# Chunk loads later, eps and low halves on GpSimd, weight sets prepared one by one

### What does this kernel compute?

```python
def layer0(z):                      # z: [i, j, c]
    zn = layer_norm(z, ln_w, ln_b)
    a = (zn @ W_ap + b_ap) * sigmoid(zn @ W_ag + b_ag) * mask
    b = (zn @ W_bp + b_bp) * sigmoid(zn @ W_bg + b_bg) * mask
    return z + einsum('ikc,kjc->ijc', a, b) @ W_z + b_z

def layer1(z):
    x = layer_norm(z, ln1_w, ln1_b)
    left  = sigmoid(x @ left1)  * (x @ left2)
    right = sigmoid(x @ right1) * (x @ right2)
    p = layer_norm(einsum('sre,kre->ske', left, right), ln2_w, ln2_b)
    return z + (einsum('rse,ez->srz', p, out_w)) * sigmoid(x @ gate)

out = layer1(layer0(x))
```

### What was edited?

- The loads of chunks 2 and 3 of the ring are issued in the same tick as those of chunks 0 and 1, and no longer as soon as their quadrant is stored.
- For the steps that don't use Newton, GpSimd adds eps itself, right before the power.
- GpSimd forms the low halves of the last 16 x steps; VectorE formed them.
- The first weight set's six loads are issued by ScalarE's queue, and no more by SyncE's; ScalarE then runs one sigmoid on one element, and issues only three of its ten other loads. SyncE takes the remaining seven at tick 1. The first set's low half is taken at tick 3 instead of 2.
- The four other sets are prepared at ticks 5, 8, 11 and 14, each on its own through all engines, with semaphores of their own; the masks are transposed at tick 18. The normalised even steps go to PSUM from step 19 on instead of 14.

```diff
-OTHERS_AT = 7
+OTHERS_AT = 5
+ACT_LOADS = 3
+OTHERS_GAP = 3
+OTHERS_DONE = OTHERS_AT + 4 * OTHERS_GAP
...
 def load_tick(n):
     stored = TICK_OF[("store", "step", STEPS * (source_of(n) + 1) - 1)]
-    if n < DIRECT + 2:
+    if n < DIRECT + CHUNK_RING:
         return max(stored, TICK_OF[("store", "step", Z_LATE - 1)])
-    if n < DIRECT + CHUNK_RING:
-        return stored
...
 def low_on_pool(m):
-    return m < X_BASE and m % 2 == 1
+    return m < X_BASE and m % 2 == 1 or X_BASE + 3 * STEPS <= m < P_BASE
...
-        NORMED_P = OTHERS_AT + 7
+        NORMED_P = OTHERS_DONE + 2
...
+        sp_loads, act_loads = act_loads[ACT_LOADS:], act_loads[:ACT_LOADS]
...
-            for dst, src in first_loads:
-                sp.dma_start(dst, src).then_inc(first_loaded, 16)
...
                 if t == 1:
-                    for dst, src in loads:
+                    for dst, src in loads + sp_loads:
                         sp.dma_start(dst, src).then_inc(loaded, 16)
...
             def root(m):        # gpsimd
                 if m - 2 >= X_BASE:
                     pool.wait_ge(normed, after(m - 2))
+                pool.wait_ge(stats_done, after(m))
+                g.tensor_tensor(var[:, m % 2], stats[:, m % 4, :, 2], c_eps[:, :], ALU.add).then_inc(var_done, 1)
                 pool.wait_ge(var_done, after(m - X_BASE))
...
+            for dst, src in first_loads:        # scalar
+                act.dma_start(dst, src).then_inc(first_loaded, 16)
+            act.wait_ge(idents, 3)
+            a.activation(sig[0:1, 0, 0, 0:1], ident[0:1, 0:1], ACT.Sigmoid)
             for dst, src in act_loads:
                 act.dma_start(dst, src).then_inc(loaded, 16)
-            act.wait_ge(idents, 3)
...
-                for n in OTHER_SETS:
-                    last = a.activation(scaled_w[n], raw[n], ACT.Copy, scale=norm_w[sets[n][5]])
-                last.then_inc(prep_a, 1)
+                a.activation(scaled_w[n], raw[n], ACT.Copy, scale=norm_w[sets[n][5]]).then_inc(scaled_a, 1)
...
-                if t == OTHERS_AT:
-                    prepare_others()
-                if t == OTHERS_AT + 2:
-                    keep_others()
-                if t == OTHERS_AT + 4:
+                for i in range(len(OTHER_SETS)):
+                    if t == OTHERS_AT + OTHERS_GAP * i:
+                        prepare_other(i)
+                    if t == OTHERS_AT + OTHERS_GAP * i + 2:
+                        keep_other(i)
+                if t == OTHERS_DONE + 2:
                     keep_masks()
...
-            def variance(m):        # vector
-                h = m % 2
-                dve.wait_ge(stats_done, after(m))
-                dve.wait_ge(rooted, after(m - X_BASE - 2))
-                v.tensor_tensor(var[:, h], stats[:, m % 4, :, 2], c_eps[:, :], ALU.add).then_inc(var_done, 1)
...
                 for m in due("low", t, "x"):
-                    low(m)
-                if t == 2:
+                    if not low_on_pool(m):
+                        low(m)
+                if t == 3:
                     keep_first()
-                if t == OTHERS_AT + 2:
-                    keep_others()
+                for i in range(len(OTHER_SETS)):
+                    if t == OTHERS_AT + OTHERS_GAP * i + 3:
+                        keep_other(i)
...
+            def prepare_other(i):        # tensor
+                pe.wait_ge(scaled_a, i + 1)
+                if i == 0:
+                    pe.wait_ge(loaded, LOADED)
+                else:
+                    pe.wait_ge(ready, 1 + i)
+                prepare(OTHER_SETS[i]).then_inc(prep_pe, 1)
```

More of the change, by code:

```diff
@@ L98 @@
               col=4, store=5, project=4, gates=5, make=6)
-X_LAGS = dict(turn=0, turn_out=0, mix=1, load=1, add=2, keep=3, stats=3, variance=3, root=3, centre=4,
+X_LAGS = dict(turn=0, turn_out=0, mix=1, load=1, add=2, keep=3, stats=3, root=3, centre=4,
               norm=4, high=4, low=5, turn_x=6, xt=6, store=7, project=0, gates=0, make=1)
-P_LAGS = dict(stats=0, variance=0, root=0, centre=0, norm=1, turn=1, turn_out=2, mix=2, spread=-1,
+P_LAGS = dict(stats=0, root=0, centre=0, norm=1, turn=1, turn_out=2, mix=2, spread=-1,
               gate=1, gate_out=3, scale=3, load=3, residual=4, store=5, gate_load=-3, project=0, gates=1, make=1)
@@ L110 @@
     "x in contraction": X_LAGS,
-    "x every other tick": dict(X_LAGS, stats=4, variance=4, root=4, centre=5, norm=5, high=5, low=6,
+    "x every other tick": dict(X_LAGS, stats=4, root=4, centre=5, norm=5, high=5, low=6,
                                turn_x=7, xt=7, store=8),
@@ L412, in triangle_layers @@
         prep_p, prep_a, prep_pe = sem("prep_p"), sem("prep_a"), sem("prep_pe")
+        scaled_a, kept_a, masks_turned = sem("scaled_a"), sem("kept_a"), sem("masks_turned")
         ready = sem("ready")
@@ L555, in triangle_layers @@
         loads_diag += [(w_pairs[h:P:2, h * C:(h + 1) * C], W_z) for h in range(2)]
+        sp_loads, act_loads = act_loads[ACT_LOADS:], act_loads[:ACT_LOADS]
         FIRST_LOADED = 16 * len(first_loads)
-        LOADED = 16 * (len(loads) + len(act_loads) + len(loads_diag))
+        LOADED = 16 * (len(loads) + len(act_loads) + len(sp_loads) + len(loads_diag))
         def by_group(columns):
@@ L719, in _ @@
             g = nc.gpsimd
-            for s in (centred_p, low_p, summed, rooted):
+            for s in (centred_p, low_p, summed, var_done, rooted):
                 pool.sem_inc(s, START)
@@ L749, in _, with prepare_bias @@
             link(last)
[L751 to L760, removed]
+            def prepare_bias(n):
+                if n == 0:
+                    pool.wait_ge(loaded, LOADED)
+                if n % 2 == 0:
+                    link(g.tensor_copy(bz_part[n // 2], bz if n == 0 else bz_rest[n // 2 - 1]))
+                else:
+                    link(g.tensor_tensor(bz_rest[n // 2], bz if n == 1 else bz_rest[0], bz_part[n // 2],
+                                         ALU.subtract))
+                if n == 4:
+                    for i in range(3):
+                        last = g.tensor_copy(bz_rows[32 * i:32 * i + 1, :], bz_part[i][32 * i:32 * i + 1, :])
+                    link(last)
             def mask_operand(n):
@@ L765, in mask_operand @@
                 if n == 0:
-                    pool.wait_ge(prep_a, 5)
+                    pool.wait_ge(masks_turned, 1)
                 if c == 0:
@@ L821, in _ @@
                     add_residual(m)
-                if t == OTHERS_AT + 1:
-                    prepare_bias()
+                if OTHERS_AT <= t < OTHERS_AT + 5:
+                    prepare_bias(t - OTHERS_AT)
                 for m in due("root", t):
@@ L847, in keep_first, with keep_other @@
                 a.activation(sets[FIRST_SET][0][:, 0, :], prep_ps[FIRST_SET], ACT.Copy).then_inc(prep_a, 1)
[L849 to L852, removed]
-                for n in OTHER_SETS:
-                    last = a.activation(scaled_w[n], raw[n], ACT.Copy, scale=norm_w[sets[n][5]])
-                last.then_inc(prep_a, 1)
[L857 to L862, removed]
+            def prepare_other(i):
+                n = OTHER_SETS[i]
+                if i == 0:
+                    act.wait_ge(loaded, LOADED)
+                    a.activation(put_bias[1][:, 0:1], norm_b[1], ACT.Copy)
+                    a.activation(ln2[:, 0:1], ln2[:, 0:1], ACT.Copy, scale=ROOT_C)
+                a.activation(scaled_w[n], raw[n], ACT.Copy, scale=norm_w[sets[n][5]]).then_inc(scaled_a, 1)
+            def keep_other(i):
+                n = OTHER_SETS[i]
+                act.wait_ge(prep_pe, 2 + i)
+                w = C if sets[n][2] is None else 2 * C
+                a.activation(sets[n][0][:, 0, :], prep_ps[n][:, 0:w], ACT.Copy).then_inc(kept_a, 1)
             def keep_masks():
-                act.wait_ge(prep_pe, 3)
+                act.wait_ge(prep_pe, 2 + len(OTHER_SETS))
                 a.activation(mask_ki[:, 0, :], ps_t[:, 0:2, :].rearrange("p a b -> p (a b)"), ACT.Copy)
                 a.activation(mask_ki[:, 1, :], ps_t[:, 2:4, :].rearrange("p a b -> p (a b)"), ACT.Copy
-                             ).then_inc(prep_a, 1)
+                             ).then_inc(masks_turned, 1)
             def gates(h):
@@ L908, in xt_out @@
                 if m == 2 * STEPS:
-                    act.wait_ge(ready, 2)
+                    act.wait_ge(ready, 1 + len(OTHER_SETS))
                 if q in resident:
@@ L1010, in _ @@
             v = nc.vector
-            for s in (stats_done, var_done, rooted_z, centred_v, normed, low_v, made, added, scaled):
+            for s in (stats_done, rooted_z, centred_v, normed, low_v, made, added, scaled):
                 dve.sem_inc(s, START)
@@ L1022, in keep_first, with keep_other @@
                 v.tensor_tensor(w[:, 1, :], prep_ps[FIRST_SET], w[:, 0, :], ALU.subtract).then_inc(ready, 1)
[L1024 to L1033, removed]
+            def keep_other(i):
+                n = OTHER_SETS[i]
```

(29 more changed lines are left out.)

### What did one profiled run look like?

How to read it: one execution, slowest core, us unless ns; L and a number is a source line. 1 busy time by engine, 2 the same in 40 slices (tenths; PEclk the granted TensorE clock), 3 DMA queues, 4 the chain that set the end, 5 groups by cost and what they waited for, 6 DMA issues and landing times.

```text
span 947.8 us, 25568 instructions
## 1 busy us (share of the span) xinstructions
PE 808.2 (85%) x9308; PEld 774.8 (82%) x9308; DVE 729.9 (77%) x2122; ACT 632.4 (67%) x881; POOL 531.8 (56%) x428
## 2 busy tenths in 40 slices
PE   3765555677999899989999999899999999999776
PEld 2654445677999899979999998899999899989775
DVE  6789979787599949992788998619970998078796
ACT  4899979766677547743567676547754776267675
POOL 3548979767266407640764444316760667068776
PEclk9689989999999999999999999999999999999999
DMA  4235665468999539868666779848981895977686
GB/s 123 57 91 151 183 193 168 154 211 314 373 294 335 154 101 289 287 203 328 233 209 202 222 245 332 302 134 251 309 255 47 232 309 184 305 250 234 207 274 200
DMA packets 154451, 211.92 MB, mean 224 GB/s; under 512 B 10712, under 2 KB 92888, under 8 KB 152280
## 3 DMA queue, kind: packets, MB, share of 16 engines
q1 hardware_dynamic: 153464, 210.18, 69.5%
q10 hardware_dynamic: 864, 0.12, 0.1%
HBM read 126.37 MB, written 83.89 MB: 222 GB/s over the span
## 4 chain that ended last, share of the span: by engine, by line
PE 43%; DVE 22%; DMA 12%; issue 10%; ACT 8%; POOL 3%; SPq 1%; DVEq 0%; POOLq 0%; ACTq 0%
PE bank L1364 18%; PE ps_w L1404 7%; DVE stats L1096 7%; DMA xin<-in_x_dram 6%; PE bank L1344 4%; PE bank L1345 4%; PE ps_t L1386 4%; DVE xc L1184 2%; PE ps_x L1415 2%; DMA xin<-x 2%; DMA xt<-xt 2%; DVE rhs L1063 1%; DVE split L1191 1%; DVE ps_t L1184 1%; DVE lhs L1063 1%
## 5 line engine op out<-in xcount | busy, mean ns | idle before, releaser
L778 POOL TENSOR_TENSOR rstd<-var,minus_half 128x8 f32<-128x8 f32 x112 | 192.9, 1722 | 260.9 <-DVE var L1157 260.9
L1364 PE MATMUL bank<-rhs,lhs 128*128 128x128 f32 x1536 | 224.9, 279 | 12.0 <-issue 5.8
L1364 PEld LDWEIGHTS bank<-rhs,lhs 128*128 128x128 f32 x1536 | 197.7, 194 | 13.9 <-issue 8.1
L795 POOL TENSOR_TENSOR xc<-xin,stats 128x504 f32<-128x504 f32 x128 | 139.0, 1086 | 58.4 <-DVE split L1191 53.1
L1415 PE MATMUL ps_x<-ident_b,split 128*128 128x128 bf16 x1024 | 84.1, 229 | 64.2 <-DVE split L1191 41.0
L879 ACT ACTIVATE sig<-bank 128x512 f32<-128x512 f32 x192 | 115.0, 609 | 32.8 <-PE bank L1345 31.7
L1415 PEld LDWEIGHTS ps_x<-ident_b,split 128*128 128x128 bf16 x1024 | 68.1, 103 | 74.4 <-DVE split L1191 46.3
L1096 DVE BATCH_NORM_STATS2 stats<-xin 128x6 f32<-128x128 f32 x512 | 118.8, 283 | 10.5 <-DMA xin<-in_x_dram 10.3
L917 ACT ACTIVATE xt<-ps_x 128x1024 bf16<-128x1024 bf16 x96 | 98.1, 1022 | 41.3 <-PE ps_x L1415 39.3
L1404 PE MATMUL ps_w<-w_out,opair 128*128 128x128 f32 x832 | 114.1, 280 | 11.5 <-ACT opair L901 10.5
L1404 PEld LDWEIGHTS ps_w<-w_out,opair 128*128 128x128 f32 x832 | 105.1, 193 | 15.7 <-ACT opair L901 14.1
(11 more groups left out here) (154 smaller groups left out, 2167.3 us busy)
## 6 DMA issues: line engine op xcount, KB each, us to landing
chunk<-xt SPq DMA_DIRECT2D x80, 512.0 KB, 4.8
xin<-in_x_dram SPq DMA_DIRECT2D x128, 256.0 KB, 3.4
xt<-xt SPq DMA_DIRECT2D x64, 512.0 KB, 5.3
x<-xin SPq DMA_DIRECT2D x64, 256.0 KB, 4.7
xin<-x SPq DMA_DIRECT2D x64, 256.0 KB, 4.9
out_dram<-xin SPq DMA_DIRECT2D x64, 256.0 KB, 4.6
spill<-lhs SPq DMA_DIRECT2D x8, 1024.0 KB, 7.7
chunk<-xcol SPq DMA_DIRECT2D x16, 512.0 KB, 4.9
```

The source lines that it names most:

```text
L778: g.tensor_tensor(rstd[:, m % 2], var[:, m % 2], minus_half[:, :], ALU.pow).then_inc(rooted, 1)
L795: g.tensor_tensor(xc[:, h, :, lo:], src[:, :, lo:], stats[:, m % 4, :, 1:2].broadcast_to([P, COLS, C - lo]), ALU.subtract).then_inc(centre ...
L1364: last = mm(bank[:, n], operand_of(q // 4, "lhs", kh)[:, c, :], operand["rhs"][:, kh, c, :], start=kh == 0, stop=kh == HALVES - 1)
```

### What were the times without the change?

| what | value |
|---|---|
| median of 3 runs | 949.6 us (949.01 to 951.22) |
| profiled execution, its own time | 949.63 us |
| its span | 947.8 us |
| busy: TensorE (PE) | 808.2 us, 85% |
| busy: VectorE (DVE) | 729.9 us, 77% |
| busy: ScalarE (ACT) | 632.4 us, 67% |
| busy: GpSimd (POOL) | 531.8 us, 56% |
| chain that ended last, by engine | PE 43%, DVE 22%, DMA 12%, issue 10%, ACT 8%, POOL 3% |
| DMA over the span | 211.92 MB, mean 224 GB/s |

### Did it help?

Change in run time: -0.77%.

The changed kernel takes 941.3 us (median of 6 runs, 938.28 to 942.69) where the kernel before takes 947.31 us (median of 6 runs, 943.52 to 951.22). The ratio is 0.9923 with a 95% interval of 0.9895 to 0.9952: 7.3 us faster (9.9 to 4.5); the two medians alone lie 6.0 us apart. The profiled run of after took 942.41 us.

What follows compares the result with a forecast made beforehand. Bounds: VectorE's chain with three waits early, TensorE from 250 us, VectorE and TensorE both nearly full in the p stage. Terms 2 + 3 + 1 + 3 + 1 + 2 = 12 us gave 937.6, named 938.5 us; range 932 to 946.

Steps and rivals of the forecast that it cites:

- six terms: Whole kernel: first weights 2, sets 3, chunk loads 1, eps 3 and 1, low halves 2; sum 12 us.
- The three terms for GpSimd's work: Eps in the p stages 3 us, eps where steps drain into a contraction 1 us, low halves 2 us.
- their 1 us: Later chunk loads: remove 4.07 us at 130.85 us, cost 3.3 us at 219 to 232 us; counted 1 us net.
- the term for the first weights: At the start: first weights on ScalarE's queue land about 2 us sooner; counted 2 us.
- 4 us less 1 forecast: Early: sets prepared one by one give back 4 us of VectorE's 4.74 us wait, minus 1 us for PSUM steps.
- the later use of PSUM: Early steps: normalised steps go to PSUM five steps later, charged 1 us against the sets' gain.
- 3 us in the p stages forecast: Two p stages with chunks, 32 steps: eps on GpSimd lightens VectorE, at most 5 us; taken as 3.
- the 1 us forecast for eps where steps drain into a contraction: Where steps drain into a contraction: eps no longer queues behind mask products; 1 us.
- Low halves on GpSimd: 2 us forecast: At 592 to 607 us: TensorE's transposes no longer wait behind an addition whose input is late; 2 us.

Runs made afterwards that it cites:

- the early part alone: Kernel before with first weights on ScalarE's queue, four other sets one by one, masks and PSUM-normalised steps later; 943.29 us, ratio 0.9927.
- GpSimd's share alone: Kernel before with eps and the low halves of the last 16 x steps on GpSimd, nothing else; 947.42 us, ratio 0.9973.
- The three later parts alone: Kernel before with later loads of chunks 2 and 3, eps on GpSimd and low halves of the last x steps on GpSimd; 944.45 us, ratio 0.9948.

### Why was the prediction right, and which of its terms were not?

**The direction and the range held; the sum was too large.** The forecast was 938.5 us, in a range of 932 to 946, from six terms that added to 12 us; measured were 941.3 us and 7.3 us of gain (9.9 to 4.5). It started from a median of 949.6 us of three runs; three more took it to 947.31 us, and two later series gave 948.88 (28 runs) and 949.61 us (21 runs). The three terms for GpSimd's work, 6 us together, were the ones mis-sized: with eps and the low halves on GpSimd and nothing else the kernel gained 2.6 us (0.3 to 4.9), and on top of the early part nothing (0.9934 for 0.9927). That the time still fell into a range of 14 us was in part luck: the later chunk loads gave rather more than their 1 us, and the term for the first weights came out nearly right for a reason that the forecast did not have.

**The main cause is the early part of the change, in the first 60 us; its term was of the right size.** The forecast gave 5 us to it: 2 for the first weights, 4 for the sets, less 1 for the later use of PSUM. With the early part alone the kernel took 943.29 us, ratio 0.9927, against 0.9923 for the whole change; three pairs of kernels that differ in the early part put it at 6.9, 3.7 and 2.4 us, 4.3 in the mean, the largest of the parts. Over four traces with the old early part and three with the new one, VectorE reaches its 17th gating product (a projection times its sigmoid) at 76.5 and 69.15 us, 7.4 us apart; at the end of the span 4.2 us of this are left in the mean.

**The sets one by one: 4 us less 1 forecast, 3.6 to 8 us seen at the 17th gating product.** From the third gating product to the 17th the four traces with the sets prepared together take 49.3, 47.8, 46.2 and 45.0 us, the three with the new early part 41.4. With the sets one by one and the old queues it is 42.3 us, so this comes with the sets (and with the masks and the PSUM steps, which moved behind them). The trace of before, from which the forecast read 4.74 us of waiting for the four sets, was the worst of the four; the others waited 4.56, 3.01 and 1.82 us. What made the difference between the four is TensorE's clock: granted at 0.53, 0.53, 0.69 and 1.00 of full speed from 32 to 43 us, in the same order. Windows of that stretch (length, busy PE, PEld, DVE, ACT, POOL; clock, DMA, GB/s), first of before:

```profile
32.00:43.00 11.00, 10.46 (x74) 9.47 (x75) 5.47 (x23) 7.21 (x14) 5.34 (x10) 0.53 0.24 72
```

then of the kernel with the later chunk loads alone, whose early part is the same:

```profile
32.00:43.00 11.00, 7.06 (x89) 6.18 (x90) 8.15 (x32) 9.85 (x18) 5.76 (x11) 1.00 0.25 72
```

and of the changed kernel:

```profile
32.00:43.00 11.00, 7.43 (x101) 6.05 (x98) 10.68 (x46) 11.00 (x18) 7.07 (x10) 1.00 0.32 80
```

A granted clock of 0.53 means that TensorE stood at its lower level, 1.2 of 2.4 GHz, for nearly all of the 11 us. The four sets' products, the first and last of them in TensorE's timeline of before,

```profile
34.12 0.79 PE L1274 MATMUL ps_t<-quad 64*128 64x128 f32 x2
...
38.18 0.63 PE L1275 MATMUL ps_t<-quad 64*128 64x64 f32 x2
```

and of the kernel with the later chunk loads alone,

```profile
33.43 0.49 PE L1272 MATMUL ps_t<-quad 64*128 64x128 f32 x2
...
35.65 0.38 PE L1273 MATMUL ps_t<-quad 64*128 64x64 f32 x2
```

took 4.69 us (34.12 to 38.81) at the lower level and 2.60 us (33.43 to 36.03) at the upper one, and VectorE and ScalarE stood behind them. The Trainium skill, "TensorE: Matmul & The Clock Gate", Part 1, says that the gate knows two ratios only, half and full; the granted 0.53 and 1.00 fit that. Spread over ticks 5 to 16, the same products have neither VectorE nor ScalarE idle behind them: in the changed kernel's row ScalarE is busy for all 11.00 us and is now the engine that bounds the stretch. In all three traces with the changed early part the clock is full from 23 to 60 us. With the sets one by one and the old queues it was low from 24.3 to 34.5 us, and the kernel still took only 943.8 us. So the change takes away the wait, and with it what the clock adds to the wait. All runs on record point the same way: of 81 runs with the sets prepared together 34 had a mean granted clock under 0.98 over the whole run, and of 37 with the sets one by one none; in before's own 49 such runs the median was 950.8 us below 0.98 and 948.1 us from 0.98 on. A mean over the whole run does not say where the clock fell.

**First weights on ScalarE's queue: 2 us forecast, 1.7 us seen, but not for the forecast's reason.** The forecast had the weights land about 2 us sooner; that step failed. ScalarE's wait for them ended at 8.66 to 9.30 us in the five traces with the old queues and at 8.51 to 8.98 in the three with the new ones, 0.3 us sooner in the mean. What came off is a row for which the forecast had no term, the loading of ScalarE's function tables. ScalarE's timeline of before:

```profile
9.01 1.28 ACT L842 ACT_TABLE_LOAD   x1 [9.01 <-DMA quad<-in_L_conv_ln_b_dram]
10.31 0.20 ACT L842 ACTIVATE quad<-quad 64x1 f32<-64x1 f32 x1
...
21.12 1.28 ACT L879 ACT_TABLE_LOAD   x1
```

and of after:

```profile
4.62 1.28 ACT L843 ACT_TABLE_LOAD   x1 [4.62 <-issue]
...
8.51 0.20 ACT L850 ACTIVATE quad<-quad 64x1 f32<-64x1 f32 x1 [2.40 <-DMA quad<-in_L_conv_ln_b_dram]
```

The sigmoid on one element draws the load into a time when ScalarE waits for the weights anyway, and the second load, ahead of the first real sigmoid, is gone: the five traces without the early sigmoid have two such loads, the three with it one. The first set's low half came 1.65 us earlier (11.66 for 13.31 us), VectorE's first gating product 1.1 us, since VectorE now waits 3.33 us for the next input load, and its third 1.7 us (27.76 for 29.46; 29.09 to 30.23 in the five traces, 27.74 to 27.83 in the three). SyncE's queue lost six loads and got seven others, so that input load goes out at 11.50 us where it went out at 10.61: the forecast looked at the weights that left the queue and not at those that came to it. No run has the early sigmoid without the moved loads; that the table loads are the larger part is read from these rows.

**The later chunk loads: 1 us net forecast, 1 to 2.4 us measured, inside the noise; the mechanism was right.** It was to remove 4.07 us and put 3.3 us on a later input load. Alone, the kernel took 946.23 us (ratio 0.9976, 0.9946 to 1.0006), and its trace gains 4.1 us at 130 us and loses 4.1 us between 208 and 230 us, where that input load lands after 10.90 us instead of 7.75. The other two traces with four chunk loads ahead have it land after 9.29 and 8.95 us, and of 4.1 us gained they still have 2.6 and 0.5 us at 260 us. The whole change without the later chunk loads measured 0.9934 (0.9914 to 0.9954), 1.0 us slower than with them. Three pairs of kernels that differ in these loads alone put them at 2.3, 2.4 and 1.0 us; none of the three is clear of the noise by itself, and the traces show at most 2.6 us left at 260 us.

**Eps on GpSimd: 3 us in the p stages forecast, at most 1 us measured.** The forecast let most of what VectorE loses come off the time, because VectorE was busy for 43.07 of 45 us of that stage; that step failed. TensorE stood at 42.06 of 45 us beside it, and the DMA engines at 0.91 of the stretch; after the change VectorE is still at 42.27, TensorE at 41.97 and the DMA engines at 0.90. Thirteen steps of the first p stage took 56.1 to 56.6 us in the four traces with eps on GpSimd and 56.3 to 57.3 in the four with it on VectorE; in the second p stage, 56.2 to 57.9 and 56.4 to 58.5. Part of the reason may be that GpSimd has its own chain, though it is busy for only 36.00 of 45 us of the stage. Its timeline of after shows a stretch without a gap from the first of these lines on:

```profile
655.86 1.29 POOL L813 TENSOR_TENSOR xin<-xin,split 128x512 f32<-128x512 f32 x1 [0.88 <-DMA xin<-x]
657.10 0.66 POOL L781 TENSOR_TENSOR var<-stats,c_eps 128x8 f32<-128x8 f32 x1
657.84 1.98 POOL L783 TENSOR_TENSOR rstd<-var,minus_half 128x8 f32<-128x8 f32 x1
659.78 1.29 POOL L813 TENSOR_TENSOR xin<-xin,split 128x512 f32<-128x512 f32 x1
```

and VectorE's normalisation beside it:

```profile
655.95 1.74 DVE L1187 TENSOR_TENSOR xc<-xc,rstd 128x512 f32<-128x512 f32 x1
```

In these lines the residual addition, eps and root fill 3.9 us of the 4.3 us of a step. Where they run beside VectorE's two-input operations each lengthens the other: the addition of eps 0.66 us for 0.205 in the median, the root 1.98 for 1.64, the normalisation 1.74 for 0.68; the last ends at 657.69 us, 0.54 us after the residual addition at 657.15. The Trainium skill, "SBUF — State Buffer", Who interferes with whom, says that a VectorE instruction with two inputs from SBUF contends with a GpSimd instruction that reads SBUF, and that the shared port pair is an exclusive lock; these durations agree with it, and it happened in before too, where one normalisation took 1.38 us. Which of the nearly full engines holds the stage, TensorE, VectorE or the DMA engines, no run separates. Nor does one separate the 1 us forecast for eps where steps drain into a contraction.

**Low halves on GpSimd: 2 us forecast, no more than 1 us measured.** From 589 to 608 us the four traces with them on GpSimd gain 2.0 to 2.3 us on the trace of before, and by 616 us they have lost 1.2 of it: TensorE, which no longer waits for VectorE's low half, waits for GpSimd's instead, as its timeline of after shows:

```profile
606.05 0.62 PE L1418 MATMUL ps_x<-ident_b,split 128*128 128x128 bf16 x8 [1.03 <-POOL split L807]
```

What remains is 0.8 to 1.1 us. Two of the three kernels with low halves still on VectorE and a trace of their own gain 1.2 us on the same trace there, and the third 0.1: the waits that were read there, 1.34 and 0.47 us of TensorE's, were in good part that one trace's, and were 0.32 and 0.25 us with the early part alone, where the low halves are still on VectorE.

**What stays open.** The three later parts alone measured 0.9948 (0.9923 to 0.9974), about 4.9 us, which is what the later chunk loads alone (2.3) and GpSimd's share alone (2.6) add up to; on top of the early part they add 0.4 us: 0.9923 with them, 0.9927 without. Either the lead of one is eaten by the other at the input loads, or the intervals, about 2.5 us to each side, carry it; no trace shows where 4.9 us would come from. Of the early lead, too, part is lost further on: behind the 17th gating product the three traces with the new early part take 3.2 us longer in the mean, as the whole change does at an input load near 440 us (9.0 us ahead of before, then 6.7). The 1 us charged for the later use of PSUM is in no run by itself.

### What carries over to other kernels?

A wait in a profile whose length hangs on the granted clock or on the landing of a transfer is one draw: read the same stretch in a second trace before it goes into a sum. When a blocking load is moved behind another, add up what stands ahead of the next urgent transfer in the queue; here 4.1 us gained near 130 us cost 1.6 to 4.1 us 90 us later. Look at the rows that a forecast has no term for: a one-element sigmoid took two table loads of 1.28 us out of ScalarE's way. Work that leaves an engine at 95% is worth its time only if the engine that takes it, and the one that is nearly as full, have room: with that moved alone, 28.8 us less on VectorE were worth 2.6 us (0.3 to 4.9), and nothing measurable on top of the early part.

### What did the runs show of the hardware that was not expected?

A cluster of fp32 products of 2.60 us took 4.69 us where TensorE's clock had fallen to its lower level just before, after a stretch (23 to 32 us) in which it was busy for 5.28 of 9 us at a mean clock of 0.81; four traces of the same early program had a clock of 0.53, 0.53, 0.69 and 1.00 there (32 to 43 us). ScalarE's table load takes 1.28 us each time; with a sigmoid as ScalarE's first function one load served the whole program, and with a copy first there were two. On GpSimd a 128x8 addition takes 0.205 us in the median and the power of the same shape 1.64 us: eight times as long, and the power alone is 194.8 us of GpSimd's 584.8.
